# Linear attention by half chunks, a shift by DMA, and folded scale and bias in a two-layer fused kernel

### Which function is being tuned?

```python
# 1. linear attention, 16 heads of 8, on a layer-normed input
q, k = phi(rope(x @ Wq.T)), phi(rope(x @ Wk.T)); v = x @ Wv.T      # phi = elu + 1
num[t] = q[t] @ sum_{s<=t} outer(k[s], v[s]);  den[t] = q[t] . sum_{s<=t} k[s]
y = (num / max(den, 1e-6)) @ Wo.T                                  # norm, add, keep; norm again
# 2. two layers, each:
h = shift_token(x)               # second half of the features comes from the row before
q, k, v = split(h @ wqkv)        # 8 heads of 64; q, k scaled to unit length, then rotary
x = x + local_attention(q, k, v) @ wo       # windows of 64 rows, looking one window back
h = layernorm(shift_token(x)) * lg + lb
a, g = split(h @ w1 + b1)        # 341 columns each
x = x + (a * gelu(g)) @ w2 + b2
# 3. norm of the result, added to the kept rows of step 1
```

### What does the change do?

- Linear attention works in two chunks of 64 rows per tile. The scores are eight matmuls of 32x64 weights and 256 columns in place of four of 32x128 and 512; the causal mask covers half as many elements; the output is 32 matmuls of 64x32 weights and 64 columns in place of 16 of 128x32 and 128. The first chunk's state is one more 128x128x128 matmul per tile, from a copy of the values of its first 64 rows.
- The attention mask of a tile goes into PSUM by four 64x64 matmuls in the quarters of the array in place of two 128x128 ones.
- The shift for the feed-forward part is four SBUF-to-SBUF DMAs per layer in place of two matmuls and two copies. h2_rows is there once per layer.
- The layer norm's gain goes into w1 and its bias into b1 at the start, so the transposed rows leave PSUM by one ScalarE copy and not two; b2 is a row of w2, in place of an add on GpSimd.
- The Newton step of the q and k norms is three VectorE instructions in place of four on GpSimd.
- The tables of planned times are new on every engine, with start times per stage, and so are the banks.

```diff
 def scores_linear(st, banks):
-                    pe.matmul(to[g][:, :], la_qk_cols[rows, a, P:2 * P],
-                              la_qexp[rows, :, :].rearrange("p s q -> p (s q)"),
-                              start=True, stop=True).then_inc(pe_as.of(st), 1)
+                    for c in range(CHUNKS):
+                        own = slice(c * CHUNK, (c + 1) * CHUNK)
+                        mm = pe.matmul(to[g][own, 0:SLOTS * CHUNK], la_qk_cols[rows, a, P + c * CHUNK:P + (c + 1) * CHUNK],
+                                       la_qexp[rows, :, own], start=True, stop=True)
+                    mm.then_inc(pe_as.of(st), 1)
 def out_linear(st, banks):
...
-                        mm = pe.matmul(to[32 * g:32 * g + 32, 0:P], la_vslot[:, a, g * SLOTS + sl, :],
-                                       la_sm[:, a, g, sl, :], start=(j == 0 and sl == 0), stop=(sl == SLOTS - 1),
-                                       skip_group_check=True)
+                        for c in range(CHUNKS):
+                            own = slice(c * CHUNK, (c + 1) * CHUNK)
+                            mm = pe.matmul(to[c][32 * g:32 * g + 32, 0:CHUNK], la_vslot[own, a, g * SLOTS + sl, :],
+                                           la_sm[own, a, g, sl, :], start=(j == 0 and c == 0 and sl == 0),
+                                           stop=(sl == SLOTS - 1), skip_group_check=True)
 def at(st, banks):
+                    pe.matmul(to[:, P:2 * P], la_phi[:, j, D:2 * D], la_va[:, j, :], start=True, stop=True,
+                              skip_group_check=True)
 def scores(st, banks):
-                    for half in range(2):
-                        pe.matmul(to[half][:, :], ident_h[:, :], mask_h[:, min(j, 1), :], start=True, stop=False,
-                                  skip_group_check=True)
+                    for w in range(2):
+                        for half in range(2):
+                            rows = slice(half * DH, (half + 1) * DH)
+                            mask = mask_h[rows, min(2 * j + w, 1), :].unsqueeze(1).to_broadcast([DH, PAIRS, P])
+                            pe.matmul(to[half][w * WIN:(w + 1) * WIN, :], ident_h[rows, rows], mask, start=True,
+                                      stop=False, skip_group_check=True)
+                def shift(st):
+                    to, of, done = h2_rows[st.l], x_att[st.l], sh_moved.of(st)
+                    sp.wait_ge(*dve_wo.at(st.of("wo", NT - 1)))
+                    sp.wait_ge(*pe_h2t.at(st, back=1))
+                    sp.dma_start(to[1:P, :, DH:D], of[0:P - 1, :, DH:D]).then_inc(done, 16)
+                    sp.dma_start(to[0:1, 1:NT, DH:D], of[P - 1:P, 0:NT - 1, DH:D]).then_inc(done, 16)
+                    sp.dma_start(to[0:1, 0, DH:D], k_cols[st.l][0:1, 0, 0:DH]).then_inc(done, 16)
+                    sp.dma_start(to[:, :, 0:DH], of[:, :, 0:DH]).then_inc(done, 16)
 def mask_linear(st, b):
-                                      bank[b[g]][:, :].rearrange("p (s q) -> p s q", s=SLOTS),
-                                      cst("causal").unsqueeze(1).to_broadcast([P, SLOTS, P]),
+                                      bank[b[g]][:, 0:SLOTS * CHUNK].rearrange("p (s q) -> p s q", s=SLOTS),
+                                      cst("causal_chunk").unsqueeze(1).to_broadcast([P, SLOTS, CHUNK]),
+                def norms(st, b):
+                    dve.tensor_tensor(t, y, y, ALU.mult).then_inc(dve_rnorm.of(st), 1)
+                    dve.wait_ge(*dve_rnorm.at(st, 1))
+                    dve.scalar_tensor_tensor(out=t, in0=t, scalar=-0.5, in1=qk_ss[l][:, a, :], op0=ALU.mult,
+                                             op1=ALU.mult).then_inc(dve_rnorm.of(st), 1)
+                    dve.wait_ge(*dve_rnorm.at(st, 2))
+                    dve.wait_ge(*pool_qk.at(st, back=2))
+                    dve.scalar_tensor_tensor(out=r, in0=t, scalar=1.5, in1=y, op0=ALU.add,
+                                             op1=ALU.mult).then_inc(dve_rnorm.of(st), 1)
 def h2t(st, b):
-                    for to in (h2_cols[:, 0, :], h2_whole):
-                        act.activation(to, bank[b[0]][:, :], ACT.Identity, bias=ln_cols[:, st.l, 1:2],
-                                       scale=ln_cols[:, st.l, 0:1]).then_inc(act_h2t.of(st), 1)
+                    copy(h2_cols[:, 0, :], bank[b[0]][:, :]).then_inc(act_h2t.of(st), 1)
...
```

More of the change, by code:

```diff
@@ L12 @@
 LA_HEADS, LA_DH = 16, 8
+CHUNK, CHUNKS = 64, 2
 GROUPS, SLOTS = 4, 4
@@ L47, in _constants @@
     put("ident", np.eye(P))
-    put("shift", np.eye(P, k=1))
     put("causal", (p[:, None] <= p[None, :]))
+    put("causal_chunk", p[:, None] % CHUNK <= np.arange(CHUNK)[None, :])
     put("block", p[:, None] // LA_DH == p[None, :] // LA_DH)
@@ L67, in _constants @@
     first = later.copy()
-    first[:WIN, :WIN] = MASKED
-    put("mask_first", np.tile(first, (1, 4)))
-    put("mask_later", np.tile(later, (1, 4)))
+    first[:, :WIN] = MASKED
+    put("mask_first", first)
+    put("mask_later", later)
     idx = np.arange(0, DH, 2, dtype=f)
@@ L102, in name @@
         return self.kind, self.l, self.j, self.n
-STARTS = [-1084, 13059, 27198, 41340, 55477, 69615, 83756, 97894, 112036, 126177, 140319, 154457, 168599, 182734, 196875, 211009]
+STARTS = {
+    "linear": [-11660, 93457, 194029, 294778, 395538, 496408, 597211, 697957, 798704, 899460, 1000221, 1101270, 1201849, 1302774, 1403426, 1504381],
+    0: [-7633, 93027, 193775, 294569, 395398, 496149, 596989, 697849, 798485, 899291, 1000272, 1101032, 1201694, 1302422, 1403587, 1504595],
+    1: [-7570, 93066, 193907, 294629, 395534, 496230, 597016, 697770, 798668, 899550, 1000241, 1101018, 1201853, 1302798, 1403616, 1505160],
+    "out": [-14676, 95160, 193906, 294784, 395439, 489830, 596737, 700050, 798066, 893423, 993601, 1101902, 1204027, 1303653, 1406429, 1544028],
+}
@@ L126 @@
+        "aqkv": [[15802, 15980, 32305, 47884]],
+        "at": [[37861, 59992, 68160, 68520]],
+        "aq": [[53706, 61062, 71394, 76750]],
+        "as": [[65658, 66443, 80081, 90036]],
+        "ao": [[66421, 68529, 92935, 102361]],
+        "awo": [[104513]],
+        "h": [[126911], [261831]],
+        "qkv": [[133967, 135321, 155970, 158096], [268234, 269503, 272904, 292333]],
+        "qkt": [[153274, 158224, 159139, 166997], [276938, 282695, 292929, 306861]],
[7 rows of a table added]
     },
     "vector": {
-        "ln_in": [[2703]],
@@ L129 @@
[L129 to L148, removed]
+        "ln_in": [[-3118]],
+        "arope": [[25229, 27545, 34520, 54158]],
@@ new lines @@
+        "phi": [[33344, 51649, 77875, 80915]],
+        "den": [[45675, 73037, 94826, 100720]],
+        "mask": [[81897, 83802, 103923, 111082]],
+        "ln_attn": [[117555]],
+        "norm_attn": [[119576]],
+        "ln_mid": [[120738]],
+        "h": [[133016], [282697]],
+        "ss": [[139773, 146751, 155262, 169137], [288234, 295327, 303705, 314776]],
+        "norms": [[141450, 152822, 164269, 170872], [291231, 298854, 307534, 317201]],
+        "rope": [[141088, 150852, 159274, 171913], [289090, 298816, 304491, 315675]],
@@ new lines @@
+        "max": [[156604, 170862, 178955, 191596], [306264, 318494, 321924, 330463]],
+        "rden": [[168537, 176033, 183048, 197299], [312995, 319351, 325924, 335903]],
+        "wo": [[180111, 195838, 203453, 208830], [323821, 335080, 344934, 369875]],
+        "ln_ffn": [[218224], [379962]],
+        "h2t": [[228194], [394134]],
+        "gate": [[243513, 245654, 255213], [401472, 402177, 403831]],
+        "w2": [[269998], [422285]],
+        "ln_out": [[430570]],
+        "norm_out": [[487051]],
@@ L162 @@
[L162 to L169, removed]
@@ L170 @@
-        "gelu": [[34843, 34847, 35234], [56048, 56147, 56443]],
+        "norm_in": [[13575]],
+        "yt": [[29706]],
+        "av": [[34039, 34492, 39833, 50171]],
+        "phi": [[38576, 47827, 59651, 61134]],
+        "slots": [[62118, 74379, 88909, 101387]],
+        "aq": [[52106, 67378, 98789, 103031]],
+        "ao": [[75693, 88878, 105097, 116299]],
+        "norm_mid": [[138822]],
+        "h": [[139266], [268549]],
+        "sq": [[141335, 146753, 154765, 160708], [278190, 284473, 296894, 305840]],
@@ new lines @@
+        "v": [[141382, 143972, 168553, 177076], [281710, 286396, 327747, 343964]],
+        "guess": [[144405, 148945, 156909, 162336], [281933, 286314, 305240, 306592]],
+        "qkt": [[151299, 161927, 163287, 175653], [301638, 305765, 305905, 329913]],
+        "exps": [[160406, 164304, 175506, 184475], [305829, 319216, 332423, 341126]],
+        "pt": [[164120, 174570, 179410, 198069], [316229, 330093, 340606, 348849]],
+        "o": [[165676, 175518, 194141, 204317], [329057, 338335, 344539, 354779]],
@@ L171 @@
+        "norm_ffn": [[229069], [380180]],
+        "h2t": [[233618], [385809]],
+        "gelu": [[245941, 247035, 248820], [392643, 397040, 397148]],
     },
     "gpsimd": {
[L173 to L186, removed]
+        "r_in": [[-2000]],
+        "ar": [[25193, 26145, 36660, 38606]],
```

(132 more changed lines are left out.)

135 lines of the change are left out of this document (48 added, 87 removed), and 30 rows, old and new, of tables (HOLD, TIMES).

### What does the profiler show before the change?

The page is one execution under the profiler, slowest core; times in us unless marked ns, Lnnn a source line. Parts: engine busy times, 40 slices in busy tenths (PEclk is TensorE's granted clock), DMA queues, the critical chain, the costliest instruction groups (busy, mean ns, idle before and its releaser), DMA issues.

```text
span 1746.6 us, 50872 instructions
## 1 busy us (share of the span) xinstructions
PE 1575.0 (90%) x17892; PEld 1110.9 (64%) x18020; DVE 1375.7 (79%) x3503; ACT 1383.1 (79%) x4309; POOL 1292.7 (74%) x1717
## 2 busy tenths in 40 slices
PE   4687999999999999999999999999999999998874
PEld 2364666767666676766766676676667666666643
DVE  4667778788888878888888888888897888877462
ACT  3366688897989888798888879798888879888773
POOL 2465778788777878878787887778788777778562
PEclk8798999999999999999999999999999999999997
DMA  4010111011011101101110101111110111111101
GB/s 129 7 29 7 35 23 35 11 29 40 21 35 35 35 17 31 39 22 33 35 35 17 44 26 26 29 35 35 31 37 19 26 29 35 29 35 29 29 23 31
DMA packets 58135, 54.51 MB, mean 31 GB/s; under 512 B 7538, under 2 KB 42780, under 8 KB 57756
## 3 DMA queue, kind: packets, MB, share of 16 engines
q1 hardware_dynamic: 57884, 51.25, 11.6%
HBM read 13.48 MB, written 8.39 MB: 13 GB/s over the span
## 4 chain that ended last, share of the span: by engine, by line
PE 38%; ACT 27%; POOL 14%; issue 10%; DVE 10%; DMA 0%; POOLq 0%; SPq 0%; ACTq 0%; DVEq 0%
ACT probs L928 8%; PE bank L690 5%; POOL qk_rows L1341 5%; POOL qk_rows L1338 5%; PE bank L717 4%; PE bank L641 4%; DVE room L1106 3%; PE bank L785 3%; PE bank L745 3%; PE bank L702 3%; PE bank L657 3%; PE bank L756 3%; PE bank L729 3%; ACT probs_t L819 3%; ACT h_cols L819 2%
## 5 line engine op out<-in xcount | busy, mean ns | idle before, releaser
L928 ACT ACTIVATE probs<-bank,s_low 128x128 f32<-128x128 f32 x1024 | 361.2, 395 | 20.3 <-DVE s_low L1154 19.7
L1338 POOL TENSOR_TENSOR qk_rows<-qk_rows,qk_tmp 128x512 f32<-128x512 f32 x256 | 332.8, 1300 | 8.6 <-DVE qk_tmp L1142 8.5
L1351 POOL TENSOR_TENSOR probs<-probs,s_rden 128x512 f32<-128x512 f32 x256 | 265.1, 1057 | 61.8 <-DVE s_rden L1163 61.8
L690 PE MATMUL bank<-wqkv_sb,h_cols 128*128 128x512 f16 x1152 | 277.6, 386 | 20.7 <-DVE h_cols L1117 14.9
L1341 POOL TENSOR_TENSOR qk_rows<-qk_rows,qk_rnorm 128x512 f32<-128x512 f32 x256 | 271.3, 1060 | 20.1
L928 ACT ACTIVATION_READ_ACCUMULATOR probs<-bank,s_low 128x1 f32 x1024 | 240.8, 235 | 0.0
L690 PEld LDWEIGHTS bank<-wqkv_sb,h_cols 128*128 128x128 f16 x1152 | 105.7, 99 | 167.6 <-issue 38.3
L819 ACT ACTIVATE probs_t<-bank 128x512 f32<-128x512 f32 x256 | 143.8, 620 | 63.9 <-PE bank L729 62.7
L1139 DVE TENSOR_TENSOR qk_rows<-bank,rope 128x512 f32<-128x512 f32 x256 | 174.9, 683 | 13.2 <-POOL qk_rows L1341 13.1
L1125 DVE TENSOR_REDUCE qk_sum<-qk_sq 128x16 f32<-128x1024 f32 x128 | 154.1, 1204 | 34.0 <-ACT qk_sq L887 33.7
L1106 DVE TENSOR_TENSOR room<-bank,const 128x512 f32<-128x512 f32 x256 | 158.6, 680 | 26.2 <-PE bank L641 26.2
(11 more groups left out here) (154 smaller groups left out, 3654.9 us busy)
## 6 DMA issues: line engine op xcount, KB each, us to landing
v_even<-v_rows SPq DMA_DIRECT2D x224, 128.0 KB, 2.3
x_in<-in_L_attn_x SPq DMA_DIRECT2D x16, 256.0 KB, 3.1
kept_rows<-x_in SPq DMA_DIRECT2D x16, 256.0 KB, 2.7
x_back<-kept_rows SPq DMA_DIRECT2D x16, 256.0 KB, 2.9
out<-x_back SPq DMA_DIRECT2D x16, 256.0 KB, 2.8
qk_rows<-in_constants SPq DMA_DIRECT2D x1, 1024.0 KB
hidden<-in_L_ffn_wqkv SPq DMA_DIRECT2D x1, 768.0 KB
qk_rows<-in_L_ffn_wqkv SPq DMA_DIRECT2D x1, 768.0 KB
```

Of the source, the lines that this page charges most:

```text
L690: mm = pe.matmul(to[:, :], h_cols[st.l][:, x_half, st.j * P:(st.j + 1) * P], wqkv_sb[:, st.l, w_half, w * INNER:(w + 1) * INNER], start=(n ...
L928: act.activation(probs[st.l][:, n, :], bank[b[half]][:, c * P:(c + 1) * P], ACT.Exp, bias=s_low[st.l][:, a, n:n + 1], accum_out=s_sum[st.l ...
L1338: pool.tensor_tensor(rows(w), rows(w), qk_tmp[l][:, w, :], ALU.add).then_inc(pool_qk.of(st), 1)
L1351: pool.tensor_tensor(probs[l][:, mine, :], probs[l][:, mine, :], s_rden[l][:, a, mine].unsqueeze(2).to_broadcast([P, PAIRS, P]), ALU.mult) ...
```

### How fast was the old version?

| what | value |
|---|---|
| median time of 3 runs | 1745.91 us (1745.42 to 1746.58) |
| span of the profiled execution | 1746.6 us |
| TensorE matmul (PE), busy | 1575.0 us, 90% |
| weight load (PEld), busy | 1110.9 us, 64% |
| VectorE (DVE), busy | 1375.7 us, 79% |
| ScalarE (ACT), busy | 1383.1 us, 79% |
| GpSimd (POOL), busy | 1292.7 us, 74% |
| mean granted TensorE clock | 0.977 of full speed |
| chain that ended last | PE 38%, ACT 27%, POOL 14%, issue 10%, DVE 10% |

### Faster or slower?

The edit cost 3.1% of the run time.

The changed kernel takes 1799.33 us (median of 4 runs, 1795.94 to 1801.93) beside 1746.24 us for the kernel before: 1.0308 times as long, with a 95% interval of 1.0289 to 1.0326. I forecast 1700 us.

What follows compares the result with a forecast made beforehand. The prediction took TensorE to set the pace; its terms summed to about minus 65 us, of which roughly two thirds, about 45 us, would come off 1746.24 us, giving 1700 us, range 1648 to 1748.

Steps and rivals of the forecast that it cites:

- The shift was booked as a pure saving: Feed-forward shift: its TensorE matmuls go, saving 20.7 us for line 764 and some 15 for its companion.
- the sentence on the slow side: Strongest way to slower: no small-tile overlap, output 70 us dearer, scores save nothing, shift latency and VectorE waits; about 1765 us.
- TensorE sets the pace, and two thirds of a cut reach the time: Steady part, five sixths of the span: TensorE busy 381 of 400 us; roughly two thirds of its saving comes through.
- A cut of some 65 us of TensorE work: Sum of the TensorE terms for masks, scores, shift, state and linear output: about minus 65 us.
- The doubtful output: Linear attention output: 2048 records in 72.9 us become 4096 of half the columns; taken as plus 20 us.
- The scores: Linear attention scores: half the columns, eight tiles side by side; 74.9 us should halve, saving 37.
- The state: Linear attention state: one additional matmul, half as wide as line 764 and twice the number, costing about 20 us.
- The masks: Attention mask matmuls in quarters: two passes of 512 columns become one, saving about 30 us over the run.
- VectorE saves 50 us in the causal mask and pays 70 for the norms: VectorE: some 50 us saved by halved mask elements, about 70 paid for three instructions in 128 steps at 186 ns.
- The new orders were taken as neutral: Planned orders: with VectorE at about 88%, they should let roughly two thirds of TensorE's saving through.
- the forecast gain of some 45 us: Whole kernel: roughly two thirds of TensorE's saving of about 65 us reaches the time, about 45 us.
- The prediction's 279 against 35 ns: Score matmuls in quarters: 35 ns a record against a mean of 279, read as time shared fourfold.

### Why was the prediction wrong?

The main cause: the shift's DMA of 127 partitions runs on about one of the 16 DMA engines (7.5% of their time, 16 GB/s), and the next issue on SyncE (the engine that issues the DMAs) takes 6.96 us behind it, in each of 32 shifts. VectorE then waits 93.1 us in all for the shifted rows. With that transfer alone split into 112 and 15 partitions the kernel took 1749.95 us in place of 1799.33, and the same issue 0.75 us: 49 us, nearly all of the 53 us by which the change is slower than the 1746 us of before.

- *The shift was booked as a pure saving: about 36 us of TensorE matmuls gone.* This is the step that failed. Its path, from the last addition to the norm, had no term in the sum; it stood only in the sentence on the slow side, as a latency, at 1765 us. In the changed kernel the path is 11.7 us, of which 6.96 are the blocked issue. The new order leaves about 10 us between the addition and the norm in its planned times, and so hides the split transfer (VectorE waits 13.8 us in all) but not the whole one. With the shift by DMA alone in the old order and with the old PSUM banks, the kernel took 2061.34 us, and 1881.69 with the transfer split: again the one engine costs, 180 us. There even the split transfer lost 137 us, but in 15 of 32 shifts it stood behind another transfer in SyncE's queue, so this loss is not its price alone.
- *TensorE sets the pace, and two thirds of a cut reach the time.* Too much was passed through. With the mask's matmuls left out, the kernel before got 22 us faster for an estimated 44 to 59 us of TensorE time (31 of it recorded), and the changed one with the split transfer 10 us for 19. That is between a third and somewhat over a half.
- *A cut of some 65 us of TensorE work.* The sum was about right. The recorded busy time fell by 44.1 us. With the 13 to 28 us of mask matmuls that have no record in the kernel before, I estimate 57 to 72. Some terms were wrong and made up for each other (the lines overlap in time, so they don't add up to the whole). The doubtful output fell by 15 us where I took 20 more. The scores fell by 27 and not 37. The state, which I took to stay but for one matmul of about 20 us, costs 57 us more (28.1, 25.5 and 25.0 in place of 21.3). The masks came out nearly as forecast: their quarters do run four side by side, 52.9 us in place of the 77.4 that all 256 of the old ones take, so 25 us of the 30 came.
- *VectorE saves 50 us in the causal mask and pays 70 for the norms.* It saves 68 (158.6 to 90.6) and pays 98 for the three small instructions. With them put back on GpSimd the kernel with the split transfer got 19 us slower, so nothing shows their move to VectorE to be a cause of the loss.
- *The new orders were taken as neutral.* They are not. With the split transfer the kernel was still only level with before. In SyncE's new order value transfers stand behind a load that waits for another transfer to land; that load alone, moved behind them, gave 21 us (1749.95 to 1728.83), beside 1744.68 for the kernel before.

Of the forecast gain of some 45 us, 16 are thus had with the transfer split and one load moved. Where the other 29 are is open. A part is the share that was taken too high: at the shares measured without the masks, 57 to 72 us of TensorE work are worth some 20 to 40 us by estimate, and not 45. The split shift still takes some microseconds, and TensorE still waits before the value matmuls, but no run took these apart. The shift by TensorE in the new order could not be compared: its additional step dealt other banks to 1128 of 1248 steps, and that kernel took 1898.07 us.

### What carries over to other kernels?

Before you trade matmuls and copies for a DMA, put its whole path into the sum: the issues one behind the other, the spread over the engines, the landing, and how far ahead of its use it starts. A shift by one partition makes 127 partitions of 128; cut such a transfer so that each piece spreads (112 and 15 here), and look at the duration of the issues behind it. In a queue that runs in a fixed order, put nothing that waits for a landing ahead of transfers that a busy engine needs.

### What did the hardware show that I had not expected?

- The cost of a badly spread transfer appears at its neighbour: the 127 KB were issued in 0.76 us, and the 0.8 KB behind them took 6.96 us; behind 15 partitions the same issue took 0.75 us.
- Four 64x64 matmuls in the quarters of the array share their time fourfold, with 512 columns as with 128. The masks take 401 ns each in the mean, but the 512 of them only 52.9 us, so 413 ns for four; one 128x128 mask of 512 columns took 384 ns. The scores of 128 columns take 35 ns a record (4096 records in 143.8 us), and with two records to a float32 matmul 70 ns each, beside 281 ns for a 128x128 one of 128 columns (143.9 us for the 512 of line 756 in the kernel before). The prediction's 279 against 35 ns looks eightfold because both records of a matmul overlap.
- A record that is missing can hide a saving. The recorded time of the masks rose from 49.2 to 52.9 us, because half of the old ones have no matmul record; a run of the same matmuls with all records showed 77.4.
- Small tiles of 64x32 with 64 columns cost 14 ns a record (4096 records in 57.5 us), 28 ns a matmul, so no floor near 35 ns a record stood in the way of the output.
